# One query row of probabilities per unit turned by DMA, scores placed at joints of both array halves

## The diff under test

- Of the 20 blocks of a unit and head, 16 are still turned by computing the scores again, now in four T groups. The other four (query tile 3 with its key tiles 3 to 6) are taken from the last S group, whose scores have queries on the partitions: ScalarE takes their exponential with the negative maximum as bias ("R", two instructions of 512), GpSimd masks one block of each head, and one DMA transpose per unit ("pd", 128 x 1024 bf16) puts them into `rows_T`, which has three buffers.
- The two 1024-column PSUM areas no longer belong to S and T. S of unit u uses `ps_A[u % 2]` and T of unit u uses `ps_A[(u + 1) % 2]`. The S group of the fifth keys comes first in a unit and not last.
- S and T groups stand no longer together at slot starts. `fill` lists the joints, the places where both lanes of half-array matmuls end within 0.08 of a matmul of each other, and each S and T is put at the joint nearest to a place of its own (`scores_at`, `turned_at`). In steady units the four T groups lie 0.85 to 0.87 of a slot apart, and the S groups 0.85 to 1.25.
- The steps of the sums of the first 512 tokens start every 48 slots and not every 35 and end about unit 49; `cx` has two buffers and not three; `b2` is loaded after attention.

```diff
@@ -30,13 +30,12 @@
 
 ARENA = 16512
 
-PAIR_OF = {3: 0, 4: 1, 2: 2, 7: 2, 0: 3, 5: 3, 1: 4, 6: 4}
-PAIR_TILES = {0: (3,), 1: (4,), 2: (2, 7), 3: (0, 5), 4: (1, 6)}
-MASKED = {0: (384, 512, 0), 1: (0, 128, 128), 2: (256, 512, 0), 3: (0, 256, 0), 4: (128, 384, 0)}
-
-
-def q_range(t):
-    return max(0, t - 4), min(3, t)
+BLOCKS = (((2, 0), (2, 1), (2, 2), (0, 0)), ((7, 3), (4, 0), (4, 1), (4, 2)), ((1, 0), (1, 1), (5, 1), (5, 2)),
+          ((3, 0), (3, 1), (3, 2), (6, 2)))
+RUNS = ([(2, 0, 3, 0), (0, 0, 1, 3)], [(7, 3, 1, 0), (4, 0, 3, 1)], [(1, 0, 2, 0), (5, 1, 2, 2)], [(3, 0, 3, 0), (6, 2, 1, 3)])
+MASKED = {0: (256, 512, 0), 1: (0, 256, 256), 2: (128, 384, 128), 3: (384, 512, 256)}
+PLACE = {block: (p, i) for p, blocks in enumerate(BLOCKS) for i, block in enumerate(blocks)}
+PLACE.update({(3 + i, 3): (4, i) for i in range(4)})
 
 
...
@@ -189,7 +188,7 @@
         high.append([(1 / parts, i >= 0 and ("h", i // 8, i % 8, part)) for part in range(parts)])
     u = n - 1
     if n >= STEADY:
-        at_a, at_b = 1, pairs // 2
+        at_a, at_b = 9, 18
     else:
         at_a, at_b = (3 * pairs // 10, 13 * pairs // 20) if n >= 0 else (48, 0)
         if n == 1:
...
@@ -214,26 +213,48 @@
 
 
 def fill():
-    where, ends = {}, {}
+    timed, ends, joints = [], {}, []
     k0 = 0
     for n in range(-1, NU):
         slots, s0 = (5, 5 * n + 1) if n >= 0 else (9, -8)
         full = lanes(n, k0)
         k0 += len(outputs(n))
         total = max(sum(cost for cost, _ in seq) for seq in full)
-        timed = []
+        starts = [[0], [0]]
+        for lane, seq in enumerate(full):
+            for cost, _ in seq:
+                starts[lane].append(starts[lane][-1] + cost)
+        for a in starts[0]:
+            b = min(starts[1], key=lambda b: abs(b - a))
+            if abs(b - a) < 0.08:
+                joints.append(s0 + min(slots - 0.01, min(a, b) * slots / total) - 1e-4)
         for lane, seq in enumerate(full):
             at = 0
             for cost, item in seq:
                 if item:
-                    timed.append((at, lane, item))
+                    timed.append((s0 + min(slots - 0.01, at * slots / total), lane, item))
+                    if item[0] in ("h", "mh") or item[0] == "vh" and item[3:] == (3, 7):
+                        ends[item[:3] if item[0] == "vh" else item[:2]] = timed[-1][0]
                 at += cost
-        for at, lane, item in sorted(timed, key=lambda x: (x[0], x[1])):
-            s = s0 + min(slots - 1, int(at * slots / total))
-            where.setdefault(s, []).append(item)
-            if item[0] == "h":
-                ends[item[1]] = s
-    return where, ends
+    return timed, ends, joints
+
+
+def scores_at(u, p):
+    if u <= STEADY:
+        return 5 * u - 8 + p
+    if u == STEADY + 1:
+        return 5 * u - 9 + p + (0.83, 0.67, 0.5, 0.33, 0)[p]
+    return 5 * u - 9 + p + (0.25, 0.4, 0.25, 0.12, 0)[p]
+
+
+def turned_at(u, p):
+    if u == NU - 1:
+        return 5 * u + (1.6, 2.5, 3.4, 4.3)[p]
+    if u < STEADY - 1:
+        return 5 * u + (2.7, 3.6, 4.5, 5.4)[p]
+    if u == STEADY - 1:
+        return 5 * u + (2.5, 3.4, 4.3, 5.15)[p]
+    return 5 * u + (2.401, 3.251, 4.121, 4.95)[p]
 
 
 CAST_FIRST = (0, 2, 1, 3, 4, 6, 7, 5)
...
@@ -247,17 +268,29 @@
 
 def slot_order():
     first, last = -8, 5 * NU
-    where, ends = fill()
-    extra = {s: [] for s in range(first, last + 1)}
-    taken = {s: [] for s in range(first, last + 2)}
-    for k, s in ends.items():
-        name = STREAM[k]
-        if k >= len(STREAM) - 3:
-            continue
-        if name[0] == "v":
-            taken[s].append(("ev", name))
-        else:
-            extra[s].append(("ev", name))
+    timed, ends, joints = fill()
+
+    def joint(at):
+        return min(joints, key=lambda x: abs(x - at))
+
+    extra = {s: [] for s in range(first, last + 2)}
+    line = [(at, 1 + lane, item) for at, lane, item in timed]
+    for u in range(NU):
+        for p in range(5):
+            at = joint(scores_at(u, p))
+            line += [(at, 0, ("S", u, p)), (at + 0.08, 3, ("M", u, p))]
+        line.append((scores_at(u, 4) + 0.85, 3, ("R", u)))
+        for p in range(4):
+            at = joint(turned_at(u, p))
+            line += [(at, 0, ("T", u, p)), (at + 0.08, 3, ("X", u, p))]
+        line.append(((ends["vh", u - 2, 0] + 0.15) if u >= 2 else ends["mh", u] + 0.1, 4, ("mc", u)))
+        if u < NU - 1:
...
@@ -299,13 +332,13 @@
             if g < NGRP - 1:
                 extra[turn[i] + (0 if g == 2 else 3 if g < NGRP - 2 else 1)].append(("lx", 4 * g + i + 4))
     for k in range(4):
-        s0 = SUM_FIRST + 35 * k
+        s0 = SUM_FIRST + 48 * k
         for step, at in SUM:
             extra[s0 + at].append((step, 0, k))
     for k in range(4):
-        extra[(223, 224, 229, 233)[k]].append(("rl", 0, k))
+        extra[(223, 224, 232, 236)[k]].append(("rl", 0, k))
         for half in range(2):
-            extra[((226, 227), (230, 231), (235, 236), (240, 241))[k][half]].append(("an", 0, k, half))
...
@@ -497,8 +506,7 @@
         return w2a[:, ic * 1024:ic * 1024 + 1024] if ic < 24 else w2b[:, (ic - 24) * 1024:(ic - 23) * 1024]
 
     ps = nc.alloc_psum_tensor("ps", [128, 4096], F32)
-    ps_S = ps[:, 0:1024]
-    ps_T = ps[:, 1024:2048]
+    ps_A = [ps[:, 0:1024], ps[:, 1024:2048]]
     ps_V = ps[:, 2048:2308]
     ps_m = ps[:, 2432:2560]
...
@@ -624,6 +635,17 @@
     def pair_no(u, p):
         return 5 * u + p + 1
 
+    rows_T = [pT[0][:, 4096:5120], pT[1][:, 4096:5120], row_sb[:]]
+
+    def prob_cols(u, hd, qi, t):
+        pair, i = PLACE[t, qi]
+        if pair == 4:
+            return rows_T[u % 3][:, 512 * hd + 128 * i:512 * hd + 128 * i + 128]
+        return pT[u % 2][:, (2 * pair + hd) * 512 + 128 * i:(2 * pair + hd) * 512 + 128 * i + 128]
+
+    def turned_no(u, p):
+        return 4 * u + p + 1
+
     def prep_no(s, k):
         return 4 * s + k
...
@@ -707,9 +729,11 @@
                 if p == 0:
                     hold(s_ja, max(emptied[holder(name)][1] for name in (("k", g, j), ("q", g, j), ("k", g + 1, j),
                                                                          ("q", g + 1, j))))
-                if p < 4:
-                    skip = first_key(g, p) - p
-                    work = [(4 * g + p, run) for run in ring_runs(4 * g + p + skip, 4 - skip)]
+                    if u >= 3:
+                        pe.wait_ge(s_ex, turned_no(u - 3, 3))
+                if p > 0:
+                    skip = first_key(g, p - 1) - (p - 1)
+                    work = [(4 * g + p - 1, run) for run in ring_runs(4 * g + p - 1 + skip, 4 - skip)]
                 else:
                     work = [(4 * g + i, (128 * i, (4 * g + i + 4) % RING * 128, 128)) for i in range(4)]
                 first = True
@@ -717,11 +741,11 @@
                     for hd in range(2):
                         rows = slice(64 * hd, 64 * hd + 64)
                         qs = (j * RING + qt % RING) * 128
-                        mm = pe.matmul(ps_S[:, 512 * hd + col:512 * hd + col + n],
+                        mm = pe.matmul(ps_A[u % 2][:, 512 * hd + col:512 * hd + col + n],
                                        qT[rows, qs:qs + 128],
                                        kT[rows, j * RING * 128 + ks:j * RING * 128 + ks + n],
                                        start=True, stop=True)
-                        if first and pair_no(u, p) > 1:
+                        if first and p > 0:
                             mm._wait_ge(s_mx, pair_no(u, p) - 1)
                         first = False
                 mm.then_inc(s_S, 1)
@@ -753,24 +777,25 @@
                 if u == 0:
                     hold(s_late, 16 * 3)
                 hold(s_mc, u + 1)
-                for qi in range(4):
+                if p == 0 and u + 1 < NU:
+                    pe.wait_ge(s_row, u + 2)
+                for i, (_, qi) in enumerate(BLOCKS[p]):
                     for hd in range(2):
                         rows = slice(64 * hd, 64 * hd + 64)
-                        mm = pe.matmul(ps_T[:, 512 * hd + 128 * qi:512 * hd + 128 * qi + 128],
+                        mm = pe.matmul(ps_A[(u + 1) % 2][:, 512 * hd + 128 * i:512 * hd + 128 * i + 128],
                                        sel[rows, 128 * qi:128 * qi + 128], mT[u % 2][rows, :],
-                                       start=(qi == 0), stop=False)
-                        if qi == 0 and hd == 0 and pair_no(u, p) > 1:
-                            mm._wait_ge(s_ex, pair_no(u, p) - 1)
-                tiles = [t for t in PAIR_TILES[p] if 4 * g + t >= FIRST]
-                for t in tiles:
-                    a, b = q_range(t)
+                                       start=(i == 0), stop=False)
+                        if i == 0 and hd == 0 and (p > 0 or u + 1 == NU):
+                            mm._wait_ge(s_ex, turned_no(u, p) - 1 if p > 0 else turned_no(u - 2, 3))
```

(131 more changed lines are left out.)

8 lines of the change are left out of this document (4 added, 4 removed).

## The computation

```python
scores = einsum('bhcqd,bhckd->bhcqk', qc, kc)      # keys with |i-j| <= 256
scores = where(valid, scores, -inf)
probs = softmax(scores, axis=-1)
out = einsum('bhcqk,bhckd->bhcqd', probs, vc)
...
x = x + layernorm(attention(layernorm(x)))
x = x + layernorm(relu(layernorm(x) @ W1 + b1) @ W2 + b2)
```

## Where the time went without the edit

| | before |
|---|---|
| median of 3 runs | 1564.36 us (1562.56 to 1807.63) |
| profiled execution | 1561.91 us |
| its span, slowest core | 1560.3 us |
| cores | 1557.3 to 1560.3 us |
| PE busy | 1537.5 us, 99% |
| PEld busy | 934.8 us, 60% |
| DVE busy | 926.9 us, 59% |
| ACT busy | 684.2 us, 44% |
| POOL busy | 393.7 us, 25% |

### One profiled run, no edit

The page is one execution under the profiler, slowest core; times in us unless marked ns, Lnnn a source line. Parts: engine busy times, 40 slices in busy tenths (PEclk is TensorE's granted clock), DMA queues, the critical chain, the costliest instruction groups (busy, mean ns, idle before and its releaser), DMA issues.

```text
span 1560.3 us, 40202 instructions; the slowest of 8 cores (1557.3 to 1560.3 us)
## 1 busy us (share of the span) xinstructions
PE 1537.5 (99%) x17576; PEld 934.8 (60%) x17656; DVE 926.9 (59%) x1571; ACT 684.2 (44%) x1002; POOL 393.7 (25%) x570
## 2 busy tenths in 40 slices
PE   7999999999999999999999999999999999999998
PEld 5676877878788888874444444444444444444444
DVE  5678999999999887744553353453452543542323
ACT  4566677777788766662232131231231231221211
POOL 2344555655555667660000000000000000000000
PEclk9999999999999999999999999999999999999999
DMA  9644444544454656778634144233343251332002
GB/s 191 140 114 93 94 100 114 114 100 114 100 121 86 141 93 88 114 153 267 182 108 123 66 135 108 84 119 105 99 126 89 95 149 56 120 95 82 27 16 79
DMA packets 137534, 171.75 MB, mean 110 GB/s; under 512 B 70160, under 2 KB 103184, under 8 KB 135056
## 3 DMA queue, kind: packets, MB, share of 16 engines
q1 hardware_dynamic: 127536, 141.90, 32.4%
q0 software_dynamic: 9824, 27.27, 11.4%
HBM read 126.15 MB, written 58.72 MB: 118 GB/s over the span
## 4 chain that ended last, share of the span: by engine, by line
PE 98%; ACT 1%; DMA 1%; issue 1%; DVE 0%; SPq 0%; ACTq 0%
PE ps L884 27%; PE ps L858 26%; PE ps L840 21%; PE ps L809 8%; PE ps L771 5%; PE ps L759 5%; PE ps L720 4%; PE ps L876 1%; DMA xe_sb<-x 1%; PE ps L827 0%; ACT xnT_sb L1100 0%; DVE neg_sb L969 0%; ACT xn_sb L1095 0%; PE ps L744 0%; PE ps L788 0%
## 5 line engine op out<-in xcount | busy, mean ns | idle before, releaser
L858 PE MATMUL ps<-x2T_sb,w_sb 128*128 128x512 bf16 x1850 | 406.5, 379 | 2.0
L1106 ACT ACTIVATE pT_sb<-ps 128x1024 bf16<-128x1024 f32 x320 | 327.5, 1023 | 169.3 <-PE ps L771 165.4
L1199 POOL TENSOR_TENSOR pT_sb<-pT_sb,masks_sb 128x512 bf16<-128x512 bf16 (+1 forms) x320 | 308.5, 964 | 228.6 <-ACT pT_sb L1106 227.6
L969 DVE TENSOR_REDUCE neg_sb<-ps 128x2 f32<-128x1024 f32 (+2 forms) x256 | 305.8, 1195 | 60.5 <-PE ps L720 57.3
L858 PEld LDWEIGHTS ps<-x2T_sb,w_sb 128*128 128x128 bf16 x1888 | 184.7, 98 | 222.5
L840 PE MATMUL ps<-wv_sb,xnT_sb 64*128 64x512 bf16 x1088 | 278.0, 376 | 0.8 <-ACT qT_sb L1132 0.4
L840 PE MATMUL ps<-xnT_sb,wk_sb 64*128 64x512 bf16 (+1 forms) x1104 | 278.2, 367 | 0.0
L840 PE MATMUL ps<-xnT_sb,wq_sb 64*128 64x512 bf16 (+1 forms) x1104 | 270.6, 354 | 0.0
L884 PE MATMUL ps<-w2a_sb,hb_sb 128*128 128x512 bf16 x970 | 217.8, 379 | 1.2
L809 PE MATMUL ps<-v_sb,pT_sb 64*128 64x65 bf16 x4944 | 201.3, 190 | 0.6 <-issue 0.5
L1030 DVE TENSOR_TENSOR f_sb<-ps,b_sb 128x1024 f32<-128x1024 f32 x31 | 38.0, 1224 | 274.5 <-PE ps L884 274.5
(11 more groups left out here) (108 smaller groups left out, 1680.7 us busy)
## 6 DMA issues: line engine op xcount, KB each, us to landing
x_sb<-x SPq DMA_DIRECT2D x62, 512.0 KB, 4.8
ctx<-cx_sb SPq DMA_DIRECT2D x64, 256.0 KB, 3.0
xo_sb<-x SPq DMA_DIRECT2D x32, 512.0 KB, 4.2
o<-f_sb SPq DMA_DIRECT2D x31, 512.0 KB, 2.9
cl_sb<-ctx SPq DMA_DIRECT2D x28, 512.0 KB, 4.1
x<-x_sb SPq DMA_DIRECT2D x28, 512.0 KB, 5.1
w2b<-w POOLq DMA_DIRECT2D x64, 128.0 KB, 3.2
w_sb<-w POOLq DMA_DIRECT2D x32, 256.0 KB, 5.2
```

The lines of the kernel that those rows point to most:

```text
L858: mm = pe.matmul(ps_h[n % 4], w1[:, ci * 1024 + e8 * 128:ci * 1024 + e8 * 128 + 128], x2T[:, e8 * 512:e8 * 512 + 512], start=(e8 == 0), st ...
L969: v.reduce_max(nb[:, 2 * p:2 * p + 2], ps_S.rearrange("p (h k) -> p h k", h=2)[:, :, 0:n], axis=AX, negate=True)._wait_ge(s_S, pair_no(u, ...
L1106: a.activation(pT[u % 2][:, 1024 * p:1024 * p + 1024], ps_T, ACT.Exp)._wait_ge(s_T, pair_no(u, p)).then_inc(s_ex, 1)
L1199: g.tensor_tensor(part, part, mask, op=ALU.mult)._wait_ge(s_ex, pair_no(u, p)).then_inc(s_mk, 1)
```

## On the chip

New time over old: 1.0171, so slower.

The changed kernel took 1589.68 us (median of 6 runs, 1587.03 to 1592.86) against 1563.19 us for the kernel before on the same chip. The ratio is 1.0171 with a 95% interval of 1.0158 to 1.0185: slower by 26.5 us, where a gain of 32 us was forecast. One of the six runs of the kernel before, at 1807.63 us, is of a slower state of the chip and is left out of the ratio.

A forecast was written before the change was run, and what follows sets the result against it. The prediction took TensorE's instruction stream to bound attention, which lies on the path that sets the end. From 1564 us, less 28 for turned groups, less 8 at joints, plus 4 for waits, it forecast 1532 us, range 1518 to 1552.

The forecast's parts named there:

- The removed work: In attention's TensorE stream, one of five turned groups leaves each of 64 units at 0.44 us, 28 us less.
- The waits at the shared score areas: In attention's shared score buffers, TensorE waits for ScalarE's exponentials and VectorE's evictions and reductions, counted as 4 us more.
- the sums as a matter off the path: In attention, the sums were expected to stay off the path that sets the end, with no time counted.
- Transposes off the path: In attention, the transposes were expected to stay off the path that sets the end, with no time counted.
- The 8 us to be regained at joints: In about 56 steady attention units, groups placed at joints regain half of 0.3 us lost to half-full lanes, 8 us.
- The way to the other side: ScalarE or VectorE about 0.2 us late in two gaps per unit: 22 us, ending at 1550; within 2% had chance 0.46.

## Review

### Why the prediction was wrong

**The removed work was right.** The prediction took one of five turned groups (scores computed a second time, with keys on the partitions) at 0.44 us out of each of 64 units, 28 us. With each reduction of the maxima over half of the columns and the row's DMA left out, so that little waiting covers the difference, units 11 to 40 spend 1.80 us each on turned groups against 2.23 us before (core 0 in both); 0.43 us times 64 is 27.5 us.

**The waits at the shared score areas were sized at 4 us; they are 28 us, and that is the main cause of the slower result.** The scores and the turned scores of successive units take turns in two areas of PSUM, and each waits until VectorE has reduced, or ScalarE has read, what stands there. The prediction compared the length of one cycle (scores, then the reduction or the exponential, 1.67 us) with the distance of the groups (1.75 us), and found just enough room. It left out what stands between in VectorE's own queue. VectorE works in program order, and five reductions of 1.2 us per unit have to come on time between evictions of v at 0.68 us, scalings of the context at 0.42 and the steps of the norms. In the changed kernel the scores that started at 404.11 us got their maxima only from 405.47 to 406.68 us, and TensorE's next scores into the same area started at 406.74 us. This made 0.40 us of waiting in nearly every steady unit, and there were others of up to 1.3 us where the products waited for the negative maxima. With each reduction over half of the columns, the changed kernel took 1561.3 us and not 1589.7, and the wait rows for VectorE were gone. The same edit was worth 35.3 us (1584.5 to 1549.2) where the row's DMA was left out, so 28 us is the lower of two measures.

The cause is VectorE's whole schedule and not one misplaced instruction. With the first reduction of each unit moved ahead of the eviction of v, its own wait went from 0.84 to 0.44 us per group and the kernel gained only 5.4 us, since TensorE then waited for the eviction and for the next reduction. With the sums of the first 512 tokens packed into units 11 to 40 as before the change, the kernel took 1603.3 us, 13.7 us more, although that same packing left TensorE 100.00 us busy of 100 in the kernel before. So the prediction was also wrong to count the sums as a matter off the path: how densely they stand was worth 14 us here. What let the old places bear a VectorE that is 94% busy is probably that groups came one slot apart all through a unit, 1.97 us on the mean for a cycle of 1.7 us. In the changed kernel with maxima halved and no DMA of the row, where hardly anything waits, turned groups start 1.78, 1.96 and 1.73 us apart in a unit and the next score groups 1.79, 1.95 and 1.74 us. That the distances do it, beside the shorter unit, is argued from these rows and was not run by itself.

**"Transposes off the path" was wrong by 5 to 12 us.** The prediction put the 64 DMAs of the row at nothing. With the row written by ScalarE straight to where the products read it, and no DMA for it at all, the kernel gained 5.2 us; with the reductions over half of the columns too, leaving the DMA out was worth 12.1 us. A plain copy of the same bytes in place of the transpose gained 1.9 us, inside the intervals, so the turning is not the main part of this cost. A part of the cost shows in stops of TensorE over 0.6 us that no engine explains: 7.4 to 13.9 us per core against 0 to 0.8 us before the change. On core 0 TensorE stood still from about 566.4 to 568.95 us between products that wait for nothing:

```profile
568.95 0.60 PE L865 MATMUL ps<-wv_sb,xnT_sb 64*128 64x512 bf16 x1 [2.59 <-issue]
```

Each of the ten stops of over 0.6 us on that core lies a multiple of 125 recorded matmuls behind the one before it, to within one, and each ends 2.3 to 3.5 us after a packet of the instruction queue has begun; that queue moved 137 packets, 2.24 MB, or 16 KB each. From 150 us on the stops of the other cores lie at the same places of that count of 125, to within two. Where such a place was crossed without a stop between 150 and 600 us, the latest packet had begun 5.1 us before (median of 517 on the eight cores); at the 31 stops there it had begun 2.5 us before the stop's end. So I read the stops as loads of TensorE's own instructions that start too late. This agrees with the Trainium skill, Runtime: NRT & Kernel Launch, section on instruction fetch mechanics, by which an engine's instructions arrive in blocks of 16 KiB, 256 instructions, by a DMA of its own; 125 instructions and their 125 weight loads nearly fill one. The section calls the crossing mostly hidden; in the kernel before it was, and here it cost up to 2.6 us at a time. In the window around this stop the DMA engines were fully used, and behind it the clock was halved (columns: us, busy us and count of TensorE, its weight loads, VectorE, ScalarE and GpSimd, granted clock, DMA share, GB/s; share of DMA 1.06 before the stop; granted clock 0.50, which is 1.2 of 2.4 GHz, behind it):

```profile
560.00:568.50 8.50, 6.18 (x123) 4.36 (x119) 5.91 (x8) 5.33 (x7) 5.86 (x8) 1.00 1.06 140
569.00:572.00 3.00, 3.00 (x42) 2.37 (x44) 1.13 (x1) 1.56 (x2) 0.45 (x1) 0.50 0.80 94
```

The row's DMA is not the only cause: without it the stops still summed to 0.7 to 10.0 us per core. What makes the rest of them is open, and so is how the DMA acts on the loads: that they queue behind its packets is argued from the full DMA engines. The stops are also not all of the cost. With the reductions over half of the columns, leaving the DMA out took 6 us of stops per core and 12.1 us of time.

**The 8 us to be regained at joints did not come.** The prediction took half of the difference between a unit's 9.89 us and its own estimate of 9.6 us for loss at badly joined lanes. Its terms (24 pairs at 0.22, five pairs of a score group and a turned group at 0.66, and 1.1) add up to 9.7, so that even by its own terms the gain would be 6 us. Summed from the trace of core 0 in units 11 to 40, what is neither scores nor turned groups took 6.50 us per unit before and 6.71 us in the changed kernel with the reductions halved and the row's DMA left out; the five score groups took 1.15 and 1.09 us. So the new places lost 0.15 us per unit, some 8 us over 55 units at this rate; why is not settled.

The account, from measured medians: 1563.2 us, less 27.5 for the turned groups, plus 28.4 for VectorE, plus 12.1 for the row's DMA once VectorE is out of the way, plus 13.5 left over, gives 1589.7 us. The 13.5 us are what the other terms leave and were not measured by themselves. As an estimate, some 8 of them are the longer stretches between groups; the stops that stay, 0 to 5.5 us per core, and some 3 us of waits for ScalarE, 2 before, are in the rest. The way to the other side that the prediction named, 0.4 us of lateness in each of 56 units, had the right mechanism, and its 22 us come near the 28 measured. It ended at 1550 us all the same, because it kept the 8 us of the joints as a gain and left out the DMA's 12 us and what is left over. The prediction itself had only 4 us for this lateness.

### What to carry to other kernels

Where an engine is full, as TensorE here, removing 2% of its work helps only if every engine that hands it buffers still comes on time: read the in-order queue of the partner (here VectorE, busy for 94% of units 11 to 40 before the change) and list, for each handover, what stands ahead of the releasing instruction, not only the length of the cycle. Halving the suspected instruction is a cheap way to price all waits for one engine at once; moving a single instruction is not, since the wait moves along. Extra DMA traffic in a stage whose program is long and straight can, as it seems here, be paid for in late instruction loads, which show as stops with no releaser at a fixed spacing of instructions.

### What the runs showed of the hardware

- TensorE stopped for 0.6 to 2.6 us, as it seems where the next block of instructions came late, mostly at the same places of the program (near 569, 622, 655, 674 and 687 us on core 0), and by a different length on each core. The waits for VectorE differed by 1 us between the cores, the stops by 6.5 us; the cores ended 9.6 us apart (1578.9 to 1588.5 us), where they had ended 3.0 us apart before.
- After the stop of 2.59 us the granted clock was at 0.50 from 569 to 572 us; the trace's record of the clock has it there for 3.4 us. After the stop of 2.38 us that ended at 654.56 us on the same core it stayed at 1.00.
- A transposing DMA of 256 KB in each unit raised the packets under 512 bytes from 70160 to 137744, and a plain copy of it left them at 71184, with 1.9 us between the two times.
